# Attention operands projected two units ahead, V laid into blocks by ScalarE, low queries padded to 64 keys, causal masks as sixteen tile matmuls

### Which function is being tuned?

```python
q = (layernorm(x) @ WQ) in heads; k = (ctx @ WK) in heads; v = (ctx @ WV) in heads
scores = (q @ k^T) / sqrt(8)
scores = where(mask[query] or key > query, -1e9, scores)   # mask: (128, 64), by query
x = x + tanh(g_xattn) * ((softmax(scores) @ v) joined @ WO)
h = layernorm(x)
p = softmax(h @ gate_w.T + gate_b); the two largest p choose and weight the experts
y = sum over the two of p_e * expert_e(h)        # silu(h w1 + b1) * (h w3 + b3) @ w2 + b2
x = x + tanh(g_ffn) * (y + shared(h))
```

### Which lines change?

Q, K and V of unit n + 2 are now projected in step n, into a QK tile with two buffers of Q and one of K, and the block-diagonal copy of K (KB) gets two buffers. V is projected by two matmuls of the whole array, and ScalarE copies it into one layout of blocks with four buffers (VX), behind the exponentials. Low queries get 64 key columns like high ones: VectorE fills the upper 32 with 1 where the query is masked and 0 otherwise, so both tiles are transposed and multiplied by V in the same way, with 64 matmuls for each unit. The mask of the low queries' upper keys on GpSimd (LOW) and its product go. The causal masks are written by sixteen matmuls on 32x32 tiles of the array.

```diff
-VC = DK + 1
-
-SETUP = 18
+VW = 2 * DK + 2
+VBUFS = 4
+
+SETUP = 4 + 3 * 4 + 7
...
+            wide = 2 * HEADS * SEQ
+            PH = LATE[:, 0:wide].rearrange("p (a g c) -> p a g c", a=2, g=4)
+            PL = LATE[:, wide:2 * wide].rearrange("p (a g h k) -> p a g h k", a=2, g=4, h=HG)
+            KB = LATE[:, 2 * wide:3 * wide].rearrange("p (a h c) -> p a h c", a=2, h=HG)
...
-            VH = sa("VH", [128, 2, 2, UB * 8, VC])
-            VL = sa("VL", [128, 2, HG, UB * 4, VC])
-            R = sa("R", [128, UT * HEADS])
+            PT = sa("PT", [128, 4, 512])
+            VX = sa("VX", [128, VBUFS, 2, 2, HEADS // 2, VW])
+            R = sa("R", [128, UT * 8, 2])
...
+                    e, f, i, u, w, v = n + 2, n + 1, n, n - 1, n - 2, n - 3
+                    if is_unit(e + 2):
+                        sp.wait_ge(x_in[e % 2], 16 * (e // 2 + 1))
+                        load_x(e + 2)
+                    if is_unit(e):
+                        sp.wait_ge(qk_out, e + 1)
+                        if e >= 2:
...
                         for j in range(HG):
-                            sp.dma_start(KB[j::HG, j, :], QK[j::HG, 1, :]).then_inc(kb_in, 16)
-                    if is_unit(f + 2):
...
+                            sp.dma_start(KB[j::HG, e % 2, j, :], QK[j::HG, 2, :]).then_inc(kb_in[e % 2], 16)
...
+                    for b in range(UB):
+                        for g in range(4):
+                            rows, cols = slice(32 * g, 32 * g + 32), slice(32 * b, 32 * b + 32)
+                            nc.tensor.matmul(S[g][cols].rearrange("p (c k) -> p c k", k=SEQ)[:, :, HALF:], IB[rows, rows],
+                                             spread(TRI[rows, :], 1, UT * HG), start=True, stop=False, tile_position=(32 * g, 32 * b),
+                                             skip_group_check=True)
...
+                                    SCORES[cols, g, t, :, k0:], QK[rows, i % 2, t * TILE + 32 * b:t * TILE + 32 * b + 32],
+                                    KB[rows, i % 2, :, SEQ * b:SEQ * b + SEQ - k0], start=False, stop=True, tile_position=(32 * g, 32 * b),
...
+                def turn(u, p, half):
...
-                            last = nc.tensor.transpose(T[half][:, o:o + 128], PH[:, u % 2, g, 128 * c:128 * c + 128], ident)
+                            if p is PH:
+                                cols = PH[:, u % 2, g, 128 * c:128 * c + 128]
+                            else:
+                                cols = PL[:, u % 2, g, 2 * c:2 * c + 2, :]
+                            last = nc.tensor.transpose(T[half][:, o:o + 128], cols, ident)
...
+                    for t in reversed(range(UT)):
+                        for hp in range(HEADS // 2):
+                            for b in range(UB):
+                                q = slice(32 * b, 32 * b + 32)
+                                o = 128 * (hp % 4) + 32 * b
+                                c = (t * (HEADS // 2) + hp) * VW
+                                last = nc.tensor.matmul(M0[q, c:c + VW], PT[:, 2 * (1 - t) + hp // 4, o:o + 32],
+                                                        VX[:, u % VBUFS, b // 2, b % 2, hp, :], start=True, stop=True,
+                                                        tile_position=(0, 32 * b), skip_group_check=True)
...
-                    if is_unit(f):
-                        pe.wait_ge(t_in[f % 2], 16 * (f // 2 + 1))
-                        if f >= 1:
-                            pe.wait_ge(vs_out, 6 * f)
-                        nc.tensor.matmul(M1[:, 0:UTOK], WQ[:, :], XCT[:, f % 2, 0, :], start=True, stop=True)
-                        nc.tensor.matmul(M1[:, UTOK:2 * UTOK], WK, XCT[:, f % 2, 1, :], start=True, stop=True).then_inc(qk_ready, 1)
                     if is_unit(u):
                         pe.wait_ge(exp_done, 2 * u + 2)
-                        pe.wait_ge(pt_out, 3 * u + 1)
-                        turn_low(u)
-                    if is_unit(f):
-                        pe.wait_ge(qk_out, f + 1)
-                        values(f)
+                        pe.wait_ge(filled, u + 1)
+                        for half in range(2):
+                            pe.wait_ge(pt_out, 4 * u + 1 + half)
+                            turn(u, PL, half)
+                    if is_unit(e):
+                        pe.wait_ge(t_in[e % 2], 16 * (e // 2 + 1))
+                        if e >= 1:
+                            pe.wait_ge(v_out, 4 * e)
+                        nc.tensor.matmul(M1[:, 0:UTOK], WQ[:, :], XCT[:, e % 2, 0, :], start=True, stop=True)
+                        nc.tensor.matmul(M1[:, UTOK:2 * UTOK], WK, XCT[:, e % 2, 1, :], start=True, stop=True).then_inc(qk_ready, 1)
                     if is_unit(u):
-                        pe.wait_ge(pt_out, 3 * u + 2)
+                        pe.wait_ge(pt_out, 4 * u + 4)
...
+                    if is_unit(e):
+                        pe.wait_ge(qk_out, e + 1)
+                        for t in range(UT):
+                            last = nc.tensor.matmul(M1[:, t * DIM:(t + 1) * DIM], XCT[:, e % 2, 1, t * TILE:(t + 1) * TILE], WV,
+                                                    start=True, stop=True)
+                        last.then_inc(v_ready, 1)
                     if is_unit(u):
-                        pe.wait_ge(pt_out, 3 * u + 3)
-                        pe.wait_ge(vs_out, 6 * (u + 1))
-                        if u == 0:
-                            pe.wait_ge(low_done, 1)
+                        pe.wait_ge(v_out, 4 * (u + 1))
                         p_v(u)
...
                 def p_out(u, c):
-                    act.wait_ge(t_ready, 3 * u + c + 1)
+                    act.wait_ge(t_ready, 4 * u + c + 1)
...
-                    for t, p in ((1, PH), (0, PL)):
+                    for t, p in ((1, PH[:, i % 2]), (0, PL[:, i % 2, :, :, 0:HALF])):
                         act.wait_ge(sub_done, 2 * i + 2 - t)
-                        nc.scalar.activation(p[:, i % 2, :, :], p[:, i % 2, :, :], ACT.Exp, scale=RQ[:, i % 2, t:t + 1]).then_inc(exp_done, 1)
+                        nc.scalar.activation(p, p, ACT.Exp, scale=RQ[:, i % 2, t:t + 1]).then_inc(exp_done, 1)
...
-                        p_out(u, 0)
-                        p_out(u, 1)
+                        for c in range(4):
...
-                    if is_unit(f):
-                        act.wait_ge(qk_ready, f + 1)
-                        if f >= 1:
-                            act.wait_ge(kb_in, 16 * HG * f)
-                        copy(QK[:, :, :], M1.rearrange("p (a c) -> p a c", a=2)).then_inc(qk_out, 1)
-                    if is_unit(u):
-                        p_out(u, 2)
-                    if is_unit(f):
-                        act.wait_ge(v_ready, f + 1)
-                        if f >= 2:
-                            act.wait_ge(pv_ready, f - 1)
-                        for j in range(2):
-                            rows = slice(SEQ * j, SEQ * j + SEQ)
-                            copy(VH[rows, f % 2, j, :, 0:DK], M1[rows, 0:UB * 8 * DK].rearrange("p (h d) -> p h d", d=DK)).then_inc(vs_out, 1)
-                        for j in range(HG):
-                            rows = slice(HALF * j, HALF * j + HALF)
-                            copy(VL[rows, f % 2, j, :, 0:DK],
-                                 M1[rows, UB * 8 * DK:UB * 12 * DK].rearrange("p (h d) -> p h d", d=DK)).then_inc(vs_out, 1)
+                    if is_unit(e):
+                        act.wait_ge(qk_ready, e + 1)
+                        if e >= 1:
+                            act.wait_ge(kb_in[(e - 1) % 2], 16 * HG * ((e - 1) // 2 + 1))
+                        copy(QK[:, 1:3, :] if e % 2 else QK[:, 0:3:2, :], M1.rearrange("p (a c) -> p a c", a=2)).then_inc(qk_out, 1)
                     if is_unit(i):
                         soften(i)
+                    if is_unit(e):
+                        act.wait_ge(v_ready, e + 1)
+                        for b in range(2):
+                            for j in range(2):
+                                copy(VX[SEQ * j:SEQ * j + SEQ, e % VBUFS, :, b, :, DK * j:DK * j + DK],
+                                     M1[SEQ * b:SEQ * b + SEQ, 0:UT * DIM].rearrange("p (t h c) -> p t h c", t=UT, c=2 * DK)
+                                     [:, :, :, DK * j:DK * j + DK]).then_inc(v_out, 1)
...
-                    nc.vector.tensor_tensor(PL[:, i % 2].rearrange("p g (h k) -> p g h k", h=HG), SCORES[:, :, 0, :, HALF:],
+                    nc.vector.tensor_tensor(PL[:, i % 2, :, :, 0:HALF], SCORES[:, :, 0, :, HALF:],
                                             spread(MX[:, 0], 3, HALF), ALU.subtract).then_inc(sub_done, 1)
+                    nc.vector.tensor_copy(PL[:, i % 2, :, :, HALF:].rearrange("p g h k -> p (g h) k"),
+                                          spread(spread(MASKED[:, i * UT:i * UT + 1], 1, HEADS), 3, HALF)).then_inc(filled, 1)
```

(112 more changed lines are left out.)

11 lines of the change are left out of this document (removed).

### What does the profiler show before the change?

How to read it: one execution, slowest core, us unless ns; L and a number is a source line. 1 busy time by engine, 2 the same in 40 slices (tenths; PEclk the granted TensorE clock), 3 DMA queues, 4 the chain that set the end, 5 groups by cost and what they waited for, 6 DMA issues and landing times. The chain is left out here.

```text
span 656.4 us, 22857 instructions
## 1 busy us (share of the span) xinstructions
PE 488.0 (74%) x9255; PEld 411.4 (63%) x9255; DVE 403.7 (61%) x1187; ACT 331.7 (51%) x805; POOL 338.9 (52%) x453
## 2 busy tenths in 40 slices
PE   3778787777778877878777467999999999995000
PEld 2566666665666656667666356888988898885000
DVE  3556767675765676757776246566666666664076
ACT  2366757575747576766765122355545555454000
POOL 3711216554545364555656764177777777677300
PEclk9999999999998999999998659999999999998555
DMA  7121132322322323223221145955666666631299
GB/s 288 34 69 42 55 103 68 116 65 78 107 82 65 103 80 113 66 85 114 75 79 51 49 136 169 293 182 177 216 198 199 204 202 194 198 98 52 67 375 348
DMA packets 61335, 86.94 MB, mean 132 GB/s; under 512 B 11024, under 2 KB 36752, under 8 KB 60944
## 3 DMA queue, kind: packets, MB, share of 16 engines
q1 hardware_dynamic: 49648, 60.47, 29.9%
q0 software_dynamic: 8704, 17.97, 8.1%
q10 hardware_dynamic: 2880, 7.06, 2.7%
HBM read 54.92 MB, written 24.28 MB: 121 GB/s over the span
## 5 line engine op out<-in xcount | busy, mean ns | idle before, releaser
L1027 POOL DMA_INDIRECT expert_results<-YW,XB x144 | 138.0, 959 | 72.9 <-ACT YW L736 38.3
L975 POOL DMA_INDIRECT routed_rows<-STAGE,IDX x128 | 126.1, 985 | 41.8 <-issue 35.2
L988 POOL TENSOR_TENSOR VE<-MV,EPSV 128x4 f32<-128x4 f32 (+1 forms) x35 | 6.8, 194 | 139.7 <-DVE MV L771 139.7
L645 ACT ACTIVATE VH<-BANKS 64x256 f32<-64x256 f32 x64 | 24.2, 379 | 105.8 <-PE BANKS L460 101.3
L736 ACT ACTIVATE YW<-YB,XB 128x128 f32<-128x128 f32 x144 | 46.0, 390 | 59.3 <-DVE YB L957 50.1
L776 DVE TENSOR_REDUCE MX<-BANKS 128x16 f32<-128x1024 f32 x32 | 39.1, 1222 | 44.3 <-PE BANKS L406 44.3
L657 ACT ACTIVATE LATE<-LATE,RQ 128x1024 f32<-128x1024 f32 x64 | 56.4, 929 | 3.8 <-POOL RQ L1003 3.0
L645 ACT ACTIVATE PT<-BANKS 128x512 f32<-128x512 f32 x96 | 55.1, 608 | 2.7 <-PE BANKS L417 1.6
L945 DVE SCALAR_TENSOR_TENSOR HT<-BANKS,LATE,SG 128x256 f32<-128x256 f32 x72 | 34.6, 484 | 34.3 <-ACT SG L726 33.9
L417 PE MATMUL BANKS<-CST,LATE 128*128 128x128 f32 x256 | 36.3, 287 | 21.6 <-ACT LATE L657 21.5
L600 PE MATMUL BANKS<-XCT,LATE 128*128 128x256 f32 x144 | 45.8, 399 | 8.7 <-DVE XCT L951 8.7
(11 more groups left out here) (123 smaller groups left out, 1180.8 us busy)
## 6 DMA issues: line engine op xcount, KB each, us to landing
LATE<-in_experts SPq DMA_DIRECT2D x72, 257.0 KB, 2.9
XB<-routed_rows SPq DMA_DIRECT2D x72, 130.0 KB, 3.1
XCT<-in_inputs_t SPq DMA_DIRECT2D x32, 256.0 KB
YC<-expert_results SPq DMA_DIRECT2D x32, 256.0 KB, 6.1
X<-in_x SPq DMA_DIRECT2D x32, 128.0 KB, 3.5
KB<-QK SPq DMA_DIRECT2D x128, 32.0 KB
out<-X ACTq DMA_DIRECT2D x16, 256.0 KB, 5.4
STAGE<-STAGE SPq DMA_DIRECT2D x7, 512.0 KB, 3.8
```

Source lines behind the costliest of these rows:

```text
L645: return nc.scalar.activation(dst, src, ACT.Copy)
L975: nc.gpsimd.indirect_dma_start(routed[:, :], bass.IndirectOffsetOnAxis(ap=IDX[:, g.buf, s, t:t + 1], axis=0), STAGE[:, g.buf, s, t, :], No ...
L1027: nc.gpsimd.indirect_dma_start(results[:, :], bass.IndirectOffsetOnAxis(ap=XB[:, b, p, a, DIM + 1:DIM + 2].bitcast(i32), axis=0), YW[:, b ...
```

### How long did it take before?

| | |
|---|---|
| time, median of 3 (lowest to highest) | 661.54 us (660.91 to 664.31) |
| profiled execution: own time, span | 658.5 us, 656.4 us |
| busy share of the span | TensorE 74%, its weight loads 63%, VectorE 61%, ScalarE 51%, GpSimd 52% |
| busy us in 80 to 160 us (80 us) | TensorE 63.03, VectorE 54.59, ScalarE 52.27, GpSimd 36.59; granted clock 1.00 |
| busy us in 320 to 400 us (80 us) | TensorE 54.15, VectorE 43.03, ScalarE 33.27, GpSimd 51.89; granted clock 0.79 |

### What happened to the run time?

| | before | changed |
|---|---|---|
| median | 662.1 us (10 runs, 657.37 to 664.48) | 634.48 us (10 runs, 631.78 to 640.97) |
| profiled execution: own time, span | 658.5 us, 656.4 us | 637.3 us, 635.5 us |
| TensorE waits in the attention part, "issue" among them | 67.4 us, 8.6 us | 54.1 us, 44.8 us |
| TensorE busy in the attention part; granted clock there | 255.1 us; 0.99 | 251.2 us; 0.98 |

What follows compares the result with a forecast made beforehand. A loop through ScalarE, VectorE and GpSimd was to bound the attention part: a unit falls from 10.7 to about 9.3 us, 43 us over 31 units, less 8 us given back, so 627 us, range 608 to 650.

Steps and rivals of the forecast that it cites:

- the waits for K and for the exponentials: TensorE in the attention part: 21.9 us for K copies and 20.1 us for ScalarE's exponentials both go, 1.4 us a unit.
- 0.74 us a unit of TensorE's own work: Masks 0.84 to 0.4 us, V projection 1.1 to 0.5, product with V 0.3 less; second low transposes add 0.6.
- The loop that was named: ScalarE evictions 2.2 us, copies 0.8, output projection and logits 1.2, logits' end to GpSimd's NB 3.5, normalised rows 0.9: 8.6.
- the 9.3 us with hand-overs: Attention part: the loop's 8.6 us plus hand-overs, taken as the new time of a unit, down from 10.7 us.
- The 8 us given back for start and end: Added back for the extra filling step, longer setup, VectorE's fill of padded queries, and last groups waiting for GpSimd's scatters.

### Why was the prediction right, and where its sum was not?

**The main cause of the measured gain is that the exponentials no longer stand behind V copies which wait for the product with V.** In the kernel before, two buffers of V made ScalarE's V copies wait for the product with V at the end of TensorE's step, and the exponentials waited behind them: 20.1 us of TensorE's time over 40 to 400 us, on a loop from product to V copies to exponentials to transposes to the next product. With a third buffer of V blocks, and nothing else of the change, the kernel before took 640.0 us, ratio 0.9615 (0.9532 to 0.9699), against 0.9596 (0.9553 to 0.9639) for the whole change. The attention part, the 31 units between VectorE's first and last reciprocal of softmax sums, took 305.7 us against 305.5. The rest of the change taken together added nothing that these runs can tell: it took away the 29.8 us that TensorE still waited for K with the third buffer alone, and 34.6 us more of waiting for instructions came in their place.

**The forecast of 627 us with a range of 608 to 650 held 634.5 us, and its direction held.** That the waits for K and for the exponentials would go was right; they went from 42.0 us to none that the list of waits shows. That the time lies so near is in part luck, since the wait which limits the changed kernel isn't the one that was named.

**The step that failed is the wait that was to come next.** The prediction took off the two waits, 42 us, and 0.74 us a unit of TensorE's own work, which left 8.6 us a unit; then it let a loop over ScalarE's four evictions, output projection, VectorE, GpSimd and the normalised rows hold a unit at 9.3 us. Waiting for instructions stood at nothing in this sum. A unit took 10.49 us over the attention part before and takes 9.85 us. There TensorE's waits for K (24.1 us) and for the exponentials (20.1 us) went, and with them 12.1 us of waiting until ScalarE had copied Q and K away, which the prediction hadn't counted. But TensorE's idle time with no semaphore behind it rose from 8.6 to 44.8 us, 1.2 us a unit more. Without that rise a unit would come to about 8.7 us, an estimate from these sums: (305.5 - 36.2) / 31.

**That idle time is TensorE waiting for its own instructions.** Stalls of over 0.6 us stand at multiples of 256 instruction records (weight loads, matmuls and semaphore waits), within 1, and a 16 KB instruction transfer runs just before them. With half the matmuls in the product with V, the same columns in each unit (the second of each two head pairs gets the first's weights), these waits fell to 12.1 us, a unit to 8.75 us and the time to 604.4 us. It isn't that there were more instructions: the kernel before has 9255 matmuls, the changed one 9127. In the kernel before TensorE waited for K between the product with V and the masks and scores, and in the changed one these three follow without such a wait. Where the wait for K is long, the waits for instructions are short: 65.4 and 9.3 us with K brought into its blocks one unit ahead again in the changed kernel, 29.8 and 10.2 us with the third buffer of V alone, none and 44.8 us in the changed kernel. So the two waits of the kernel before weren't simply to be had: part of the wait for K was also time in which instructions came.

**The loop that was named is there, but shorter.** In the changed kernel ScalarE still waits 37.7 us for TensorE's transposes, so the loop has room. With half the matmuls in the product with V, waits for it do appear, 6.9 us for the normalised rows and 7.7 us for the attention output within the attention part, at 8.75 us a unit: the loop takes no more than that, and the 9.3 us with hand-overs was too long.

The Trainium skill, "Runtime: NRT & Kernel Launch", section "Instruction fetch mechanics", says that an engine's instructions come in 16 KiB blocks of 256 instructions, the cost of each crossing mostly hidden. The spacing of the stalls and the instruction queue in the profile of the changed kernel agree with the block (1.18 MB in 72 packets, 16.4 KB each):

```profile
q8 instruction: 72, 1.18, 0.8%
```

"Mostly hidden" holds for the kernel before (8.6 us of such waits), not for the changed one (44.8 us).

**TensorE's own work shrank by less than said.** Per unit, by the busy time of each line over the units it served, the masks fell from 0.62 to 0.34 us, the V projection from 1.14 to 0.69 and the product with V from 1.8 to 1.56, but the transposes rose from 1.74 to 2.3 and the scores from 1.34 to 1.59. TensorE's busy time in the attention part fell from 255.1 to 251.2 us, 0.13 us a unit, where the prediction had 0.74. Part of the difference is the step that the prediction read: its masks took 0.84 us at a granted clock of 0.65, while 29 of the 32 units have 0.61 us. Putting the four whole-array masks back into the changed kernel left the time the same (633.2 us): TensorE's busy time rose by 5.2 us, and its waits for instructions fell from 44.8 to 30.3 us. The sixteen tile masks put alone into the kernel before left 662.9 us (ratio 0.9952, 0.9901 to 1.0003); at the lower granted clock of that profile, 0.95 against 0.99, TensorE was no less busy, so it doesn't show why.

**The longer lead for K is needed by the new order; that it gains by itself isn't shown.** With K brought into its blocks one unit ahead again the changed kernel took 684.4 us, more than the kernel before, and waited 65.4 us for K, as the changed step projects Q and K later.

**The 8 us given back for start and end were too many.** The prediction gave them back for a longer filling and setup and for the last groups' scatters. In the profiled runs the first unit came 4.0 us earlier and the end took 2.7 us longer.

**What stays open.** Moving the V projection between product and scores, 0.69 us of few instructions, left 638.4 us (ratio 0.9595, 0.9527 to 0.9664) and 42.9 us of stalls. So the stalls depend on how many instructions follow each other without a wait, as the runs with half the matmuls and with the wait for K put back show, but when a block is asked for, and why it came no sooner there, isn't settled. The longer lead for K alone in the kernel before wasn't tried, so what the wait for K cost there stays open. Nor was the changed kernel with its exponentials put back behind the product with V.

### What carries over to other kernels?

Don't take two waits of one engine off the time as if they were free: ask which loop each lies on, and what else comes in while the engine waits. Here the wait for K was also time for instructions to arrive, and with it gone the engine waited for those. Before a large change, try the one more buffer that lets an in-order engine get past a copy. When TensorE fills up with small matmuls, count the instructions that follow each other without a wait, as well as the columns.

### What did the runs show of the hardware?

TensorE can wait for its own instructions: 33 stalls of 0.7 to 2.0 us in the changed kernel up to 380 us, at distances of 256, 512, 768 or 1024 records within 1, with 2.7 to 4.1 us from the entry of one block to the first record of the next where the records between are small tile matmuls. Sixteen 32x32 matmuls of 256 bf16 columns took 0.33 us in a row, and four of the whole array 0.61 us, with no difference in the kernel's time. Halving the number of matmuls at equal columns took the product with V, where no stall fell into it, from 1.42 to 1.70 us for 128 matmul records down to 0.77 to 0.91 us for 64: in this kernel such small matmuls are paid for by number.
